# Cross attention: the eight pieces of the coming batch's keys and values, two in each of four steps instead of four in each of two

## The chip, the core and the metric

One Trainium2 chip, one core of it. The metric is the device time of the whole kernel in microseconds, the median of several runs. The core has five engines that run at the same time and meet through semaphores: TensorE (PE in the profile; its weight loads are PEld), VectorE (DVE), ScalarE (ACT), GpSimd (POOL) and SyncE (SP), which here only starts transfers.

## What is computed

A transformer of four layers on `x`, 8 batches of 256 tokens of width 128. Layers 0, 1 and 3 begin with a cross attention of 16 heads of width 8 to a context of 1601 tokens; layer 2 has another, windowed one. A feed-forward part or a mixture of experts follows in each layer. The change touches the three cross attentions alone:

```python
q = _split_heads(query @ Wq.T + bq)
k = _split_heads(key @ Wk.T + bk)
v = _split_heads(value @ Wv.T + bv)
scores = jnp.einsum('bhqd,bhkd->bhqk', q, k)
scores = scores * tau[:, :, None, None] + delta[:, None, None, :]
scores = scores / jnp.sqrt(jnp.asarray(DK, scores.dtype))
p_attn = jax.nn.softmax(scores, axis=-1)
x = jnp.einsum('bhqk,bhkd->bhqd', p_attn, v)
```

`key` and `value` are both the context of the batch (1601 x 128). All of it is in float32.

## The kernel before

**Steps and periods.** One attention is 32 steps: a step `s = b * 4 + g` does four heads (group `g`) of batch `b`. A step has 7 periods, `i` from 0 to 6; a period handles two chunks of 128 keys for the four heads (period 6 has the last 65 keys). In a period TensorE computes scores (`scores`, L589) into a ring of three PSUM banks, ScalarE takes each bank with an exponential (`exponentials`, L715) into `probs`, and TensorE multiplies the exponentials of the period before by the values (`values`, L607) into `o_ps`.

**Guards.** The softmax needs a row maximum ahead of the exponentials. For the step after, TensorE computes the scores a first time as 16 `guard` products (L574) that alternate between two pairs of PSUM banks, and VectorE reduces each to partial maxima (L761). Two guards stand in a period, three in periods 1 and 3 (`GUARD_SHARE`). In period 5 VectorE joins the maxima (L770), TensorE turns them (`turn_max`, L561), VectorE adds them to the queries (`shift`, L778).

**Side items.** Into this pattern other work is put, at the end of a period's instructions on TensorE and ScalarE, by `side_items(s, i)`: the queries `Q` of the step two ahead in period 2 (L534, taken by ScalarE at L693), the transpose `AT` of the finished attention of the batch before in period 4 of group 0, and the eight pieces of the next batch's keys and values. A key piece `K0` to `K3` is `wk` times 512 columns of the context tile `ctxT` (`K3` has only 65 columns; L525), taken by ScalarE into `kfull` (L673). A value piece `V0` to `V3` is four products of 128 keys each with `wv` (`V3` has one, of 65 keys; L528), taken into `vc` (L683, L685). Before, `K0` to `K3` stand in group 0 and `V0` to `V3` in group 1, each in periods 0, 1, 3 and 4 (`PIECES`). Groups 2 and 3 have no piece, and the last batch (`b` = 7) has none at all, since no batch follows it. `late_items` puts two items into the guard ring, `T` in period 2 and `WO` in period 5 of group 0. All side items take their PSUM bank from the same two rings, and the number of each in its ring is worked out ahead by `rings()`.

**What else hangs on the pieces.** When `V3` has been computed, SyncE may overwrite `ctxT` with the context of the batch after next (`load_context`, L466). When `K3` has been taken, GpSimd splits `kfull` into a high and a low part (`split_keys`, L871 and L873), SyncE writes them to `key_stacks` in HBM (`write_stacks`, L471) and reads them back, stacked four heads at a time, into `kst` of each group (`fill_stack`, L478), which must wait until the scores of the step that uses the old `kst` are done. When `V3` has been taken, GpSimd adds the bias and spreads the values into `vx`, one group at a time (`spread`, L847); between these it splits the queries (`split_queries`, L860 to L866). SyncE and GpSimd each work through one queue in the order in which the code is written.

**At the start of a step.** In period 0, TensorE finishes the step before (`values` of its period 6); ScalarE then copies `o_ps` away (`take_output`, L706), and only after that may TensorE begin the products of its own step with the values (L607), which it does in period 1.

Of the kernel before, what the change touches and what calls it, by code (L numbers as in the profile page):

```python
# [50 lines left out]
GUARD_SHARE = [2, 3, 2, 3, 2, 2, 2]  # L51
TURN = PERIODS - 2
AHEAD = sum(GUARD_SHARE[TURN:])
PIECES = [0, 1, 3, 4]
GUARD_HALF = [0, 1, 0, 1, 0, 1, 0, 1, 0, 0, 1, 0, 1, 1, 0, 1]
GUARDS = len(GUARD_HALF)
assert sum(GUARD_SHARE) == GUARDS == J // 2 * QT * len(RUNS) and sum(GUARD_HALF) * 2 == GUARDS
# [17 lines left out]
    return half, n % len(RUNS), n // len(RUNS)  # L75


def side_items(s, i):


    b, g = divmod(s, G)
    items = []
    if g < 2 and i in PIECES and b + 1 < B:
        items.append(f"{'KV'[g]}{PIECES.index(i)}")
    if g == 0 and i == 4 and b > 0:
        items.append("AT")
    if i == 2 and s + 2 < STEPS:
        items.append("Q")
    return items
# [298 lines left out]
def attention(nc, t, m, stack, layer):  # L388

    tag = f"L{layer}"  # L390
    with ExitStack() as ctx:
# [71 lines left out]
        @block.sync  # L463
        def _(sp):
            def load_context(b):
                sp.dma_start(ctxT[:, :], t["ctxT"][b]).then_inc(ctx_in, 16)  # L466

            def write_stacks(b):
                sp.wait_ge(klow_ready, b + 1)
                for part, half in enumerate((khigh, klow, khigh)):  # L470
                    sp.dma_start(stack[b, :, part * DK:(part + 1) * DK, :], half[:, :].bitcast(F32)).then_inc(stack_out, 16)  # L471

            def fill_stack(b, g):
                sp.wait_ge(stack_out, 48 * (b + 1))
                sp.wait_ge(m["rows_out"], ROWS_OUT)
                if b > 0:
                    sp.wait_ge(score_filled, last_score((b - 1) * G + g))
                sp.dma_start(kst[g][:, :].bitcast(F32),  # L478
                             stack[b, g * J:(g + 1) * J, :, :].rearrange("j r l -> (j r) l")).then_inc(kst_in[g], 16)

            sp.dma_start(wk[:, :], t[f"{tag}_WkT"]).then_inc(w_in, 16)
            sp.dma_start(bk[:, :], t[f"{tag}_xcond_bk"][:, None]).then_inc(w_in, 16)
            load_context(0)
            sp.dma_start(wq_in[:, :, :, :], t[f"{tag}_Wq_groups"]).then_inc(w_in, 16)
            sp.wait_ge(m["bq_out"], BQ_OUT)
            sp.dma_start(bq[:, :], m[f"bq{layer}"]).then_inc(w_in, 16)
            for name, where in (("Wv", wv), ("Wo", wo)):
                sp.dma_start(where[:, :], t[f"{tag}_{name}T"]).then_inc(w_in, 16)
            sp.dma_start(bv[:, :], t[f"{tag}_xcond_bv"][None, :].to_broadcast([P, D])).then_inc(w_in, 16)
            sp.dma_start(bo[:, :], t[f"{tag}_xcond_bo"][None, :].to_broadcast([P, D])).then_inc(w_in, 16)  # L490
            write_stacks(0)
            for g in range(G):
                fill_stack(0, g)
            sp.wait_ge(score_filled, SCORE_RING[-1, "V3"] + 1)
            load_context(1)
            for b in range(B - 1):
                write_stacks(b + 1)
                fill_stack(b + 1, 0)
                if b + 2 < B:
                    sp.wait_ge(score_filled, SCORE_RING[b * G + 1, "V3"] + 1)  # L500
                    load_context(b + 2)
                for g in range(1, G):
                    fill_stack(b + 1, g)
            sp.wait_ge(w_in, LOADS * 16)

        @block.tensor
        def _(pe):
# [118 lines left out]
            for s in range(STEPS):  # L626
                b, g = divmod(s, G)
                for i in range(PERIODS):
                    to, first, past = guards_in(s, i)
                    ks = list(range(first, past)) if to < STEPS else []  # L630
                    scores(s, i, 2)
                    for k in ks[0:1]:
                        guard(to, k)
                    s1, i1 = (s, i - 1) if i > 0 else (s - 1, PERIODS - 1)
                    if s1 >= 0:
                        values(s1, i1, 0)
                    s2, i2 = next_scores(s, i)
                    if s2 < STEPS:
                        scores(s2, i2, 0)
                    for k in ks[1:2]:  # L640
                        guard(to, k)
                    if s1 >= 0:
                        values(s1, i1, 1)
                    for name in side_items(s, i):
                        n = SCORE_RING[s, name]
                        if name == "Q":
                            queries(s + 2, n)
                        elif name == "AT":
                            turn_att(b - 1, n)
                        else:  # L650
                            keys_or_values(name, b + 1, n)
                    for k in ks[2:]:
                        guard(to, k)
                    if i == TURN and s + 1 < STEPS:
                        turn_max(s + 1, GUARD_RING[s + 1, "R"])
                    for name in late_items(s, i):
                        if name == "T":
                            turn_output(s - 1, GUARD_RING[s, "T"])
                        else:
                            project_out(b - 1, GUARD_RING[s, "WO"])  # L660
# [6 lines left out]
        def _(act):  # L667
# [62 lines left out]
            for s in range(STEPS):  # L730
                b = s // G
                for i in range(PERIODS):
                    for h in (2, 3):
                        exponentials(s, i, h)
                    s2, i2 = next_scores(s, i)
                    for h in (0, 1) if s2 < STEPS else ():
                        exponentials(s2, i2, h)
                    if i == 0 and s > 0:
                        take_output(s - 1)
                    for name in side_items(s, i):  # L740
                        n = SCORE_RING[s, name]
                        if name == "Q":
                            take_queries(s + 2, n)
                        elif name == "AT":
                            take_turned_att(b - 1, n)
                        elif name[0] == "K":
                            take_keys(int(name[1]), b + 1, n)
                        else:
                            take_values(int(name[1]), b + 1, n)
            take_output(STEPS - 1)  # L750
            take_turned_att(B - 1, SCORE_RING[STEPS, "AT"])

# [86 lines left out]
        def _(pool):  # L839
            def spread(b, g):  # L840


                s = b * G + g
                pool.wait_ge(score_taken, SCORE_RING[(b - 1) * G + 1 if b else -1, "V3"] + 1)
                if b > 0:
                    pool.wait_ge(pv_done, pv_groups(s - G, PERIODS - 1))
                nc.gpsimd.tensor_tensor(vx[:, g * J:(g + 1) * J, :, 0:DK],  # L847
# [38 lines left out]
            for b in range(B):  # L886
# [3 lines left out]
                    split_keys(b + 1)  # L890
                split_queries(b * G + 3)
                if b + 1 < B:
                    spread(b + 1, 0)
                    split_queries(b * G + 4)
                    spread(b + 1, 1)
                    split_queries(b * G + 5)
                    spread(b + 1, 2)
# [1053 lines left out]
```

## Time and profile before

| | us |
|---|---|
| median of three runs | 3295.57 |
| lowest and highest of them | 3284.21, 3311.19 |
| the profiled execution, in all | 3263.96 |
| its span | 3262.2 |
| PE busy | 2777.9 (85%) |
| DVE busy | 2369.5 (73%) |
| ACT busy | 2019.7 (62%) |
| POOL busy | 694.6 (21%) |
| mean granted TensorE clock | 0.877 of full speed |

The three attentions lie at about 105 to 755, 898 to 1537 and 2375 to 3025 us of the span. A step boundary in what follows is the start of the third exponential of a step (its period 0), which is where ScalarE stands when TensorE turns to the new step. The profile's clock column gives the mean granted clock of a stretch, 1.00 being 2.4 GHz and 0.50 being 1.2 GHz; the clock has only these two levels, so 0.83 is a stretch that ran a third of its time at the lower one. Instructions of TensorE are pipelined, so a stretch that shows it busy throughout is not a proof that it could do nothing more.

### The profile page before, as it was taken

Reading aid. Unit: us, or ns where it says so; the run is one execution under the profiler, and the core shown is the slowest. Engines: PE = TensorE matmul, PEld = TensorE weight load, DVE = VectorE, ACT = ScalarE, POOL = GpSimd, SP = SyncE. Lnnn points to the kernel's source line nnn. Section 1 sums busy time; section 2 is a strip of 40 time slices with the busy share of each in tenths; the row PEclk is TensorE's granted clock in tenths of the full one; section 3 lists DMA queues with packets and bytes.
Section 4 is the critical chain, followed back from the end, with each engine's and each line's share of the span. In section 5 each row is a group of like instructions: output and inputs, shape, how many; then the busy total and the mean of one; then the engine's idle time right before and its main releaser. Section 6 shows DMA issues by size and latency. Waiting matters only on the chain. (4 is left out here: it accounts for less than half of the span.)

```text
span 3262.2 us, 60779 instructions
## 1 busy us (share of the span) xinstructions
PE 2777.9 (85%) x22767; PEld 1535.5 (47%) x22770; DVE 2369.5 (73%) x3332; ACT 2019.7 (62%) x4011; POOL 694.6 (21%) x599
## 2 busy tenths in 40 slices
PE   1899999994499999998689966759599999999398
PEld 1444444442244444443467744535344444444266
DVE  2788878875588888886566656756588888885587
ACT  1578778874278778787345532225377877877254
POOL 2122222210322222220321112314312222220132
PEclk9899989985599999998799978968789999997599
DMA  5322222200222222220200011100222222220100
GB/s 142 111 82 91 79 76 92 72 12 7 97 75 89 79 85 83 82 72 2 66 13 1 1 45 59 60 30 2 97 72 82 82 82 82 82 72 11 41 1 13
DMA packets 56017, 197.52 MB, mean 61 GB/s; under 512 B 6901, under 2 KB 26237, under 8 KB 55733
## 3 DMA queue, kind: packets, MB, share of 16 engines
q1 hardware_dynamic: 55732, 193.73, 18.2%
q8 instruction: 178, 2.92, 0.4%
q14 instruction: 107, 0.87, 0.1%
HBM read 127.09 MB, written 66.63 MB: 59 GB/s over the span
## 5 line engine op out<-in xcount | busy, mean ns | idle before, releaser
L761 DVE TENSOR_REDUCE L_partmax<-L_guard 128x2 f32<-128x804 f32 x1536 | 1480.4, 994 | 316.8 <-PE L_guard L574 284.5
L715 ACT ACTIVATE L_probs<-L_score 128x512 f32<-128x512 f32 (+1 forms) x2688 | 1364.1, 565 | 395.9 <-PE L_score L589 387.2
L607 PE MATMUL L_o_ps<-L_probs,L_vx 128*32 128x256 f32 (+1 forms) x9984 | 858.1, 418 | 15.9 <-issue 15.6
L589 PE MATMUL L_score<-L_qs,L_kst 32*128 32x256 f32 (+1 forms) x4992 | 778.0, 348 | 15.2 <-ACT L_probs L715 15.2
L574 PE MATMUL L_guard<-L_kst,L_qg 32*128 32x402 f32 x3072 | 694.3, 470 | 55.8 <-DMA L_kst<-key_stacks 41.7
L589 PEld LDWEIGHTS L_score<-L_qs,L_kst 32*128 32x128 f32 (+1 forms) x4992 | 490.9, 191 | 474.8 <-ACT L_probs L715 206.5
L574 PEld LDWEIGHTS L_guard<-L_kst,L_qg 32*128 32x128 f32 x3072 | 293.8, 195 | 194.6 <-DVE L_partmax L761 84.0
L607 PEld LDWEIGHTS L_o_ps<-L_probs,L_vx 128*32 128x32 f32 (+1 forms) x9984 | 205.0, 111 | 236.5 <-issue 137.2
L1459 ACT ACTIVATE e_gated<-e_g_ps 128x512 f32<-128x512 f32 x224 | 133.9, 598 | 262.2 <-PE e_g_ps L1371 261.9
L860 POOL CAST L_tqh<-L_tq 128x256 fp32r<-128x256 f32 x96 | 38.8, 405 | 1184.3 <-ACT L_tq L693 1183.9
L1526 DVE TENSOR_TENSOR e_hid<-e_gated,e_l_ps 128x512 f32<-128x512 f32 x224 | 154.2, 688 | 150.9 <-PE e_l_ps L1371 143.7
L1512 DVE TENSOR_TENSOR e_hid_low<-e_hid,e_hid_high 128x512 fp32r<-128x512 f32 x224 | 221.5, 989 | 15.5 <-ACT e_hid_high L1445 15.2
L1485 POOL TENSOR_TENSOR e_xc_low<-e_xc,e_xc_high 128x512 fp32r<-128x512 f32 x96 | 126.1, 1314 | 381.1 <-ACT e_xc_high L1439 380.4
L847 POOL TENSOR_TENSOR L_vx<-L_vc,L_bv 128x416 f32<-128x416 f32 x96 | 102.2, 1068 | 234.7 <-PE L_o_ps L607 154.3
L1445 ACT ACTIVATE e_hid_high<-e_hid 128x512 fp32r<-128x512 f32 x224 | 139.4, 622 | 1.9 <-DVE e_hid L1526 1.9
L525 PE MATMUL L_score<-L_ctxT,L_wk 128*128 128x512 f32 x192 | 99.6, 612 | 45.6 <-DMA L_bo<-in_L_xcond_bo 45.6
L1369 PE MATMUL e_y_ps<-e_hid_high,e_w_high 128*128 128x512 f32 x224 | 102.2, 456 | 31.4 <-DVE e_hid_low L1512 30.9
L673 ACT ACTIVATE L_kfull<-L_score,L_bk 128x512 f32<-128x512 f32 x96 | 57.0, 597 | 91.7 <-PE L_score L525 90.0
L1311 POOL TENSOR_TENSOR e_w_low<-e_w_stage,e_w_high 128x1536 fp32r<-128x1536 f32 (+2 forms) x24 | 50.2, 2094 | 272.7 <-ACT e_w_high L1307 271.9
L786 DVE RECIPROCAL L_rcp<-L_guard 128x8 f32<-128x8 f32 x96 | 19.9, 208 | 113.1 <-PE L_guard L554 113.1
L1369 PE MATMUL e_l_ps<-e_xc_high,e_w_high 128*128 128x512 f32 x224 | 92.9, 415 | 2.9 <-POOL e_xc_low L1485 2.9
L862 POOL TENSOR_SCALAR L_tqm<-L_tqh,low_rows 128x256 f32<-128x256 f32 x96 | 93.0, 969 | 9.7
(335 smaller groups left out, 3257.4 us busy)
## 6 DMA issues: line engine op xcount, KB each, us to landing
L_kst<-key_stacks SPq DMA_DIRECT2D x96, 800.5 KB, 4.4
key_stacks<-L_khigh SPq DMA_DIRECT2D x48, 800.5 KB, 6.3
L_ctxT<-in_ctxT SPq DMA_DIRECT2D x24, 800.5 KB, 4.6
key_stacks<-L_klow SPq DMA_DIRECT2D x24, 800.5 KB, 7.5
w_ctxT<-in_ctxT SPq DMA_DIRECT2D x8, 800.5 KB, 6.5
e_w_stage<-in_L_experts SPq DMA_DIRECT2D x8, 768.0 KB, 4.3
w_ctxn<-in_ctx SPq DMA_DIRECT2D x8, 768.0 KB
key_stacks<-ones_line SPq DMA_DIRECT2D x6, 800.5 KB
```

The lines of the kernel that those rows point to most:

```text
L574: last = nc.tensor.matmul(ps[:, 512 * a:512 * a + RUN], qg[s % 2][rows, q * P:(q + 1) * P], kst[g][rows, RUNS[run]:RUNS[run] + RUN], start ...
L589: done = nc.tensor.matmul(ps[0:chunk_rows(c), (c - 2 * i) * S:(c - 2 * i + 1) * S], kst[s % G][rows, keys(c)], qs[s % 2][rows, :], start=T ...
L607: last = nc.tensor.matmul(o_ps[32 * j:32 * j + 32, 0:S], vx[0:rows, g * J + j, c, :], probs[place][0:rows, c % 2, :], start=c == 0, stop=c ...
L715: nc.scalar.activation(probs[unit % PROBS][0:rows, :, :].rearrange("p c q -> p (c q)")[:, 0:wide], score_ps[n % SBANKS][0:rows, 0:wide], A ...
L761: nc.vector.tensor_reduce(partmax[:, q, 2 * half:2 * half + 2, run], bank(n)[:, :].rearrange("p (a w) -> p a w", a=2)[:, :, 0:RUN], axis=A ...
L847: nc.gpsimd.tensor_tensor(vx[:, g * J:(g + 1) * J, :, 0:DK], vc[:, :, g * ROWS:(g + 1) * ROWS].rearrange("p c (j e) -> p j c e", e=DK), bv ...
L1369: nc.tensor.matmul(out, w[0], x[0], start=start, stop=False)
L1445: nc.scalar.activation(hid_high[v % BUFS][:, :], hid[v % 2][:, :], ACT.Copy).then_inc(hid_high_ready, 1)
L1459: nc.scalar.activation(gated[v % 2][:, :], g_ps[v % 2][:, :], ACT.Silu).then_inc(silu_done, 1)
L1485: nc.gpsimd.tensor_tensor(xc_low[e % BUFS][:, :], xc[e % 2][:, :], xc_high[e % BUFS][:, :].bitcast(F32), ALU.subtract).then_inc(xc_low_rea ...
L1512: nc.vector.tensor_tensor(hid_low[v % BUFS][:, :], hid[v % 2][:, :], hid_high[v % BUFS][:, :].bitcast(F32), ALU.subtract).then_inc(hid_low ...
L1526: nc.vector.tensor_tensor(hid[v % 2][:, :], gated[v % 2][:, :], l_ps[v % 2][:, :], ALU.mult).then_inc(hid_ready, 1)
```

## The change

The pieces are put two into each step, in periods 0 and 4, for all four groups. Group 0 has `K2` and `K3` of the next batch, group 1 `V0` and `V1`, group 2 `V2` and `V3`, and group 3 `K0` and `K1` of the batch after next. In step 0 the four key pieces of batch 1 stay in periods 0, 1, 3 and 4, since no earlier step could have held two of them. SyncE loads the next context after `V3` in group 2 instead of group 1, behind `fill_stack` of group 1; GpSimd spreads groups 0 and 1 both after the fifth split of queries.

```diff
-PIECES = [0, 1, 3, 4]
+PIECES = [0, 4]
+FIRST_PIECES = [0, 1, 3, 4]
...
+def piece_batch(s):
+    b, g = divmod(s, G)
+    return b + 2 if g == G - 1 else b + 1
...
 def side_items(s, i):
     b, g = divmod(s, G)
     items = []
-    if g < 2 and i in PIECES and b + 1 < B:
-        items.append(f"{'KV'[g]}{PIECES.index(i)}")
+    if s == 0:
+        items += [f"K{FIRST_PIECES.index(i)}"] if i in FIRST_PIECES else []
+    elif i in PIECES and piece_batch(s) < B:
+        name, half = [("K", 2), ("V", 0), ("V", 2), ("K", 0)][g]
+        items.append(f"{name}{half + PIECES.index(i)}")
...
             for b in range(B - 1):
                 write_stacks(b + 1)
                 fill_stack(b + 1, 0)
+                fill_stack(b + 1, 1)
                 if b + 2 < B:
-                    sp.wait_ge(score_filled, SCORE_RING[b * G + 1, "V3"] + 1)
+                    sp.wait_ge(score_filled, SCORE_RING[b * G + 2, "V3"] + 1)
                     load_context(b + 2)
-                for g in range(1, G):
-                    fill_stack(b + 1, g)
+                fill_stack(b + 1, 2)
+                fill_stack(b + 1, 3)
...
                 s = b * G + g
-                pool.wait_ge(score_taken, SCORE_RING[(b - 1) * G + 1 if b else -1, "V3"] + 1)
+                pool.wait_ge(score_taken, SCORE_RING[(b - 1) * G + 2 if b else -1, "V3"] + 1)
...
                 split_queries(b * G + 3)
                 if b + 1 < B:
+                    split_queries(b * G + 4)
                     spread(b + 1, 0)
-                    split_queries(b * G + 4)
                     spread(b + 1, 1)
                     split_queries(b * G + 5)
                     spread(b + 1, 2)
```

In the two calls on TensorE and the two on ScalarE, `b + 1` becomes `piece_batch(s)`.

On TensorE, at the start of a group-2 step (the first one, batch 0), there stood before, from the step's first scores to its first product with the values (x4 is four matmuls; `L_score` a bank of the score ring):

```order
L589 MATMUL L_score<-L_qs,L_kst 128x256 x4
L574 MATMUL L_guard<-L_kst,L_qg 128x402 x2
L607 MATMUL L_o_ps<-L_probs,L_vx 32x256 x4
L589 MATMUL L_score<-L_qs,L_kst 128x256 x4
L574 MATMUL L_guard<-L_kst,L_qg 128x402 x2
L589 MATMUL L_score<-L_qs,L_kst 128x256 x4
L574 MATMUL L_guard<-L_kst,L_qg 128x402 x2
L607 MATMUL L_o_ps<-L_probs,L_vx 32x256 x4
```

and after the change, at the same place (the line numbers are 13 higher):

```order
L602 MATMUL L_score<-L_qs,L_kst 128x256 x4
L587 MATMUL L_guard<-L_kst,L_qg 128x402 x2
L620 MATMUL L_o_ps<-L_probs,L_vx 32x256 x4
L602 MATMUL L_score<-L_qs,L_kst 128x256 x4
L587 MATMUL L_guard<-L_kst,L_qg 128x402 x2
L541 MATMUL L_score<-L_wv,L_ctxT 128x128 x4
L602 MATMUL L_score<-L_qs,L_kst 128x256 x4
L587 MATMUL L_guard<-L_kst,L_qg 128x402 x2
L620 MATMUL L_o_ps<-L_probs,L_vx 32x256 x4
```

The value piece `V2` (L541) now stands between the last product of the step before and the scores of period 1; a group-3 step has the key piece `K0` at that place.

On SyncE, the transfers of batch 0 that prepare batch 1 and load the context of batch 2 stood before as:

```order
L471 DMA key_stacks<-L_khigh 16x8x1601
L471 DMA key_stacks<-L_klow 16x8x1601
L471 DMA key_stacks<-L_khigh 16x8x1601
L478 DMA L_kst<-key_stacks 128x1601
L466 DMA L_ctxT<-in_ctxT 128x1601
L478 DMA L_kst<-key_stacks 128x1601 x3
```

and now stand as:

```order
L483 DMA key_stacks<-L_khigh 16x8x1601
L483 DMA key_stacks<-L_klow 16x8x1601
L483 DMA key_stacks<-L_khigh 16x8x1601
L490 DMA L_kst<-key_stacks 128x1601 x2
L478 DMA L_ctxT<-in_ctxT 128x1601
L490 DMA L_kst<-key_stacks 128x1601 x2
```

The load of the context moved behind the second of the four fills.

## Rows read from the trace of the kernel before

**Rows 1.** The page: busy shares, then the granted clock by fortieths of the span.

```profile
PE 2777.9 (85%) x22767; PEld 1535.5 (47%) x22770; DVE 2369.5 (73%) x3332; ACT 2019.7 (62%) x4011; POOL 694.6 (21%) x599
PEclk9899989985599999998799978968789999997599
```

**Rows 2.** Busy time by stretch: one step each of groups 0, 1, 2, 3.

```profile
core 0: us, PE busy (x) PEld busy (x) DVE busy (x) ACT busy (x) POOL busy (x), PEclk, DMA share, GB/s
345.50:366.80 21.30, 21.14 (x209) 10.13 (x208) 16.86 (x22) 17.22 (x35) 8.24 (x6) 1.00 0.06 23
366.80:387.20 20.40, 20.40 (x227) 11.49 (x226) 16.56 (x22) 16.80 (x36) 3.12 (x4) 1.00 0.67 219
307.30:325.20 17.90, 17.35 (x201) 8.50 (x202) 16.30 (x22) 15.01 (x32) 3.08 (x4) 1.00 0.14 49
491.10:508.90 17.80, 17.24 (x197) 8.43 (x194) 16.26 (x22) 14.92 (x31) 3.08 (x4) 1.00 0.14 49
```

**Rows 3.** Timeline, PE, where a group-2 step (no piece) starts.

```profile
307.33 0.64 PE L607 MATMUL L_o_ps<-L_probs,L_vx 65*32 65x256 f32 x8
...
308.12 0.73 PE L589 MATMUL L_score<-L_qs,L_kst 32*128 32x256 f32 x3
309.08 0.38 PE L589 MATMUL L_score<-L_qs,L_kst 32*128 32x256 f32 x2 [0.23 <-ACT L_probs L715]
...
309.89 0.64 PE L607 MATMUL L_o_ps<-L_probs,L_vx 128*32 128x256 f32 x8 [0.31 <-issue]
```

**Rows 4.** Timeline, ACT, the same place.

```profile
306.75 2.77 ACT L715 ACTIVATE L_probs<-L_score 128x512 f32<-128x512 f32 x5
309.40 0.39 ACT L706 ACTIVATE L_osb<-L_o_ps 128x256 f32<-128x256 f32 x1
```

**Rows 5.** Timeline, PE, where a group-1 step (V0 in period 0) starts.

```profile
366.82 0.64 PE L607 MATMUL L_o_ps<-L_probs,L_vx 65*32 65x256 f32 x8
...
367.96 1.16 PE L528 MATMUL L_score<-L_wv,L_ctxT 128*128 128x128 f32 x8
369.05 0.39 PE L589 MATMUL L_score<-L_qs,L_kst 32*128 32x256 f32 x2
```

**Rows 6.** Busy time by stretch, around a group-2 start at 387.2.

```profile
380.40:387.20 6.80, 6.80 (x80) 3.24 (x81) 6.38 (x9) 5.13 (x13) 1.07 (x1) 1.00 0.56 173
387.20:389.60 2.40, 1.98 (x21) 0.96 (x20) 2.10 (x3) 2.38 (x6) 0.00 (x0) 1.00 0.47 192
389.60:392.00 2.40, 2.27 (x22) 0.89 (x22) 1.56 (x2) 1.75 (x5) 0.00 (x0) 0.61 0.03 7
392.00:396.40 4.40, 4.40 (x35) 1.92 (x32) 3.22 (x4) 2.51 (x5) 0.00 (x0) 0.50 0.00 0
```

**Rows 7.** Busy time by stretch: groups 0 and 1, first and last of batches 1 to 6.

```profile
184.80:226.50 41.70, 41.55 (x434) 21.61 (x432) 33.44 (x43) 34.02 (x70) 11.34 (x10) 1.00 0.36 119
...
587.20:628.90 41.70, 41.55 (x431) 21.62 (x428) 33.44 (x44) 34.03 (x70) 11.34 (x10) 1.00 0.31 98
```

**Rows 8.** Busy time by stretch: groups 2 and 3 of batches 0 to 6, attention one, with sum.

```profile
149.10:184.70 35.60, 34.48 (x391) 16.91 (x388) 32.52 (x43) 29.79 (x61) 6.16 (x8) 1.00 0.14 49
...
387.20:427.80 40.60, 39.47 (x390) 18.36 (x390) 32.94 (x42) 29.83 (x61) 6.14 (x8) 0.83 0.13 43
...
628.90:668.10 39.20, 38.08 (x392) 17.81 (x388) 33.01 (x43) 29.91 (x61) 6.15 (x8) 0.87 0.13 45
sum 268.60, PE 260.77 PEld 123.23 DVE 229.52 ACT 208.91 POOL 43.08; mean PE 37.25 PEld 17.60 DVE 32.79 ACT 29.84 POOL 6.15
```

**Rows 9.** The same for the second and the third attention: batch 6 and sum.

```profile
1424.50:1461.00 36.50, 35.38 (x389) 16.85 (x388) 32.62 (x42) 29.74 (x60) 6.16 (x8) 0.95 0.14 48
sum 268.10, PE 260.25 PEld 122.76 DVE 229.52 ACT 208.81 POOL 43.08; mean PE 37.18 PEld 17.54 DVE 32.79 ACT 29.83 POOL 6.15
...
2898.80:2937.90 39.10, 37.97 (x391) 17.81 (x388) 32.92 (x43) 29.81 (x61) 6.14 (x8) 0.87 0.14 45
sum 268.40, PE 260.55 PEld 123.16 DVE 229.40 ACT 208.73 POOL 43.06; mean PE 37.22 PEld 17.59 DVE 32.77 ACT 29.82 POOL 6.15
```

**Rows 10.** Busy time by stretch: the last batch (no pieces) of each attention.

```profile
668.10:752.40 84.30, 82.35 (x737) 36.49 (x734) 46.63 (x64) 58.03 (x119) 5.16 (x7) 0.74 0.02 7
1461.00:1534.40 73.40, 70.39 (x741) 33.48 (x736) 46.20 (x65) 58.31 (x119) 5.15 (x7) 0.93 0.02 8
2937.90:3022.20 84.30, 82.37 (x739) 36.28 (x734) 46.68 (x64) 58.03 (x118) 5.17 (x7) 0.74 0.02 7
```

**Rows 11.** Timeline, PE then SP queue: V3 at 381.50, and transfers behind it.

```profile
381.50 0.43 PE L528 MATMUL L_score<-L_wv,L_ctxT 128*65 128x128 f32 x2
...
381.96 0.34 SPq L466 DMA_DIRECT2D L_ctxT<-in_ctxT  x1
384.81 40.85 SPq L478 DMA_DIRECT2D L_kst<-key_stacks  x3
```

**Rows 12.** DMA issues on the page (KB each, median us to landing); tile L_ctxT.

```profile
L_ctxT<-in_ctxT SPq DMA_DIRECT2D x24, 800.5 KB, 4.6
...
DMA to landing us min/median/max: 4.1/4.6/18.2
```

More of the change, by code:

```diff
@@ L650, in _ @@
                         else:
-                            keys_or_values(name, b + 1, n)
+                            keys_or_values(name, piece_batch(s), n)
                     for k in ks[2:]:
@@ L746, in _ @@
                         elif name[0] == "K":
-                            take_keys(int(name[1]), b + 1, n)
+                            take_keys(int(name[1]), piece_batch(s), n)
                         else:
-                            take_values(int(name[1]), b + 1, n)
+                            take_values(int(name[1]), piece_batch(s), n)
             take_output(STEPS - 1)
```

## The prediction

> **What bounds the kernel now.** I read the page first, then the busy times by stretch of single attention steps, then the timeline of TensorE and ScalarE at a step's start, then the granted clock around it. TensorE is busy for 85% of the span, more than any other engine [rows 1], but that mean mixes three attentions with other stages, and the change touches the attentions alone. In a step of group 0 or 1, those with four pieces, TensorE is busy for 21.14 of 21.30 and 20.40 of 20.40 us, while VectorE has 16.9 and 16.6 and ScalarE 17.2 and 16.8 [rows 2]. TensorE sets the pace there. In steps of groups 2 and 3, which have no piece, the step takes 17.9 and 17.8 us and TensorE is busy for 17.35 and 17.24 [rows 2], so about 0.55 us is idle. The timeline says where. At the start of the step TensorE waits 0.23 us for an exponential and then 0.31 us ahead of the first product with the values [rows 3]; the latter is put down to nothing, but it stands right behind ScalarE's copy of `o_ps` at 309.40, 0.39 us long, which that product must wait for [rows 4]. Period 6 of a step is short, so TensorE runs into the next step ahead of ScalarE. In a group-1 step the same place holds `V0`, 1.1 us long from 367.96, and the next matmul at 369.05 starts with no idle time before it [rows 5].
>
> The second thing to see is the clock. Ahead of a group-2 start TensorE is busy for all of 6.80 us at 1.00. In the first 2.40 us of the step it is busy for 1.98. Within the next 2.40 us the clock falls (0.61 on average) and it is then 0.50, the 1.2 GHz level, for 4.4 us [rows 6]. Groups 0 and 1 show 1.00 in each of the six pairs of batches 1 to 6, 41.70 us every time [rows 7]. The seven pairs of group-2 and group-3 steps in batches 0 to 6 take from 35.60 us at a clock of 1.00 up to 40.60 us at 0.83 [rows 8], with the same count of matmuls to within two (x391 and x390): the difference is the clock.
>
> The Trainium skill has such a case (TensorE: Matmul & The Clock Gate, section "A second HAM failure mode: psum-queue depth-cycling"): short idle moments between groups of matmuls that cycle through PSUM banks make the clock swing between its levels. The trace agrees as far as it goes, with 0.23 and 0.31 us of idle time ahead of a fall.
>
> **The change, part by part.** It adds and removes no arithmetic: 8 pieces per batch before and after, the same instructions on TensorE and ScalarE.
>
> 1. *Two pieces leave periods 1 and 3 of groups 0 and 1.* The saving is TensorE time, since TensorE is busy throughout there. A group-1 step is 20.40 us; less the 17.35 us that TensorE works in a bare step, three full pieces and `V3` occupy 3.05 us, or about 1.0 us for a full piece.
>
> 2. *They return in periods 0 and 4 of the other steps.* Again about 1.0 us of TensorE each. Part 1 and this one cancel in TensorE's work; what does not cancel is the idle time that a piece covers. So at full clock a batch goes from the sum of its four steps, 77.4 us, to TensorE's busy time in them, 76.13 [rows 2], of which 0.16 us is idle time in group 0 that may stay: about 1.1 us, or 0.55 us for each group-2 or group-3 step that gets a piece in period 0. These are group 2 of batches 0 to 6 and group 3 of batches 0 to 5 (batch 6 has no batch 8 to prepare): 13 steps, three times, 39 x 0.55 = **21.5 us**. I take this value because the piece in period 0 is longer (1.1 us) than both waits together (0.54 us), and ScalarE does its copy ahead of taking the piece. Bounds: a full piece in period 4 is not in the trace. It may hide up to 0.5 us more, if that period has slack as period 0 has, or not hide at all; the busy figures give no slack there, so I take none. With 39 full pieces arriving in period 4 (`V1` seven times, `K1` six times, in three attentions) the far end is 39 x 0.5 = 20 us more gain. On the other side, the idle time may stay in full: 0.
>
> 3. *The clock.* With the idle time gone, the falls that follow it should go. Their cost in the profile: the 21 pairs sum to 268.60 + 268.10 + 268.40 = 805.1 us [rows 8, 9]; at full clock they would take 21 x 35.6 = 747.6, so 57.5 us. The last step of batch 6 keeps its idle time. Its pairs lose 3.6, 0.9 and 3.5 us [rows 8, 9]; I leave half of that, 4.0 us. Gain **53.5 us**. Bounds: 0 and 57.5.
>
> 4. *The last batch* of each attention has no pieces before or after. It takes 84.30 us at a clock of 0.74 in two attentions and 73.40 at 0.93 in one [rows 10], by how the falls happen to come. The change shifts when it starts, so each may land anywhere between: I take 0, with -22 us (both long ones become short) and +11 (the short one becomes long) as ends.
>
> 5. *SyncE's context load.* `V3` moves from group 1 to group 2, so the load that waits for it has only periods 5 and 6 and part of period 0 until `K0` in group 3 reads it; before, it had two steps. `V3` ends at 381.93, the load is issued at 381.96 [rows 11] and lands 4.6 us later in the median [rows 12], at 386.6. A piece in the next step's period 0 starts 1.16 us after the boundary (367.96 less 366.8) [rows 5], which here is 387.2 + 1.16 = 388.4. The margin is 1.8 us. The fill issued at 384.81 already overlapped this load before. Cost 0; queued behind the load on SyncE are the fills of groups 2 and 3, which wait for the end of scores in groups 2 and 3 anyway. The fill of group 1, now ahead of the load, waits for the scores of group 1, long over by then.
>
> 6. *GpSimd* is busy for 3.1 to 8.2 us of a step [rows 2]. Its spreads of groups 0 and 1 come one step later and still a step ahead of their use. `K3` stays in period 4 of group 0, so splitting and writing the keys keeps its time. *ScalarE* has 1.8 us more in group 1 than in a bare step for its four pieces [rows 2], so two cost it about 1 us: 16 us in steps of about 19. Cost 0; the cover is TensorE, which needs longer.
>
> Sum: 21.5 + 53.5 = 75.0 us. Against the profile's own total, 3263.96 - 75.0 = 3189.0 us (span 3187.2). The median of the runs shown is 31.6 us above the profiled execution, and the profile is below all three. Taking the difference as it is, 3295.57 - 75.0 = **3220.6 us**.
>
> **The rivals.**
>
> *The idle time goes, the falls stay.* Falls would then depend on something other than the wait, such as the lean scores with few rows in use; only 21.5 us is gained: 3274.1 us. Against it: the 12 steps of groups 0 and 1 in batches 1 to 6 have the same lean periods 2, 5 and 6 and show 1.00 [rows 7]. The skill's table of advice on the same page ("Why this matters for your kernels") warns only of much longer idle gaps than these; by that, covering them would leave the clock where it is, and this rival would be the outcome. The trace speaks against that rule, with falls behind 0.55 us. Chance 0.09.
>
> *The falls spread, and it gets slower.* Groups 0 and 1 now hold dense pieces (128 rows in use, where scores use 32) in periods 0, 1, 3 and 4; afterwards they have them in 0 and 4 only, as all steps do. If it is density in periods 1 to 3 that keeps the clock up, all 84 steps of batches 0 to 6 lose what the 42 lose now, 57.5 / 42 = 1.37 us each: 57.5 more, less 21.5, so 3331.6 us. It decides as soon as groups 0 and 1 lose more than (21.5 + 53.5) / 42 = 1.8 us a step, with groups 2 and 3 cured. Against it: in bare steps the fall begins within the first 4.8 us [rows 6], not later. Chance 0.05.
>
> *`K0` waits for its context.* Each of the 18 group-3 steps with `K0` would stall by what the landing exceeds 1.8 us of margin, and a stall could bring a fall of its own, about 2.5 us by the rows (38.1 against 35.6 would be one such). With a stall of 1 us that is 18 x 3.5 = 63 us given back: 3284 us. It makes the kernel slower from a stall of 1.7 us, a landing of 8.1 us. The longest landing in the trace, 18.2 us [rows 12], is the first load of all, behind other transfers. Chance 0.04.
>
> *It does nothing measurable*, because the wait moves to another place of period 1 (ScalarE copies `o_ps` late, since the piece takes its bank in between): 3295 us. Group 1 shows the contrary [rows 5]. Chance 0.04.
>
> **How the numbers follow.** The forecast has 0.78. Its own range is 3185 (the 31.6 us that the runs have over the profile being falls too, and going with the rest, and a little of the last batches) to 3250 (half of the 57.5 us stay). Leaving all rivals out would leave out more than 2 in 10, so the range reaches to the first rival: 3185 to 3278. About 1%, or 33 us, can be told from no change here. Faster by over 1% means below 3262.6: the forecast and a mild case of the late context, 0.80. Within 1%: the first rival, the fourth and some of the third, 0.13. Slower: 0.07.
>
> **What would show it.** Busy time by stretch: group-2 and group-3 steps at about 18.4 and 19.3 us, with TensorE busy throughout and a clock of 1.00; group 1 at 19.3 and group 0 at 19.4. In the timeline no idle time ahead of the matmul behind the piece in period 0. No wait of L538 for a transfer of `L_ctxT`. The mean clock above 0.877. The forecast is wrong if groups 0 and 1 show clocks below 1.00, if TensorE still waits in period 1, or if `K0` waits in group 3.

## The result

| | before | after |
|---|---|---|
| median, first set of runs (4 each) | 3303.38 us | 3200.50 us |
| lowest to highest | 3284.21 to 3324.19 | 3189.76 to 3203.97 |
| median, another chip (11 and 6 runs) | 3270.01 us | 3188.70 us |
| profiled execution, in all | 3263.96 us | 3203.97 us |
| its span | 3262.2 us | 3202.1 us |

The ratio of after to before is 0.968, with a 95% interval of 0.961 to 0.975; on the second chip it is 0.974 (0.970 to 0.978). Ratios and intervals, here and below, come from the single runs and not from the two medians, so they can differ from the quotient of the medians by about 0.005 at most. The four runs before are the three of the table ahead of the prediction and one more, of 3324.19 us. The kernel became 81 to 103 us faster in the runs and 60 us in the two profiled executions. Forecast were 75 us less and 3220.6 us.

The page of the changed kernel, its busy shares and the granted clock by fortieths, against [rows 1]:

```profile
PE 2737.4 (85%) x22770; PEld 1519.9 (47%) x22770; DVE 2361.6 (74%) x3332; ACT 2012.5 (63%) x4011; POOL 694.7 (22%) x599
PEclk9899999975599999996699988877879999998599
```

The mean busy share of TensorE did not move: busy time and span shrank together. The steps tell more. Busy time by stretch of one batch, groups 0, 1, 2, 3 in turn (us of the stretch, then busy us and count of PE, PEld, DVE, ACT, POOL, then clock, DMA share, GB/s):

```profile
338.00:357.50 19.50, 19.28 (x209) 9.51 (x212) 16.72 (x22) 16.00 (x34) 8.23 (x6) 1.00 0.07 27
357.50:376.60 19.10, 19.04 (x215) 10.19 (x217) 16.40 (x21) 15.87 (x33) 2.05 (x3) 1.00 0.59 192
376.60:395.10 18.50, 18.45 (x205) 9.46 (x204) 16.33 (x21) 15.53 (x32) 4.14 (x5) 1.00 0.26 86
395.10:414.40 19.30, 19.24 (x205) 8.94 (x206) 16.41 (x21) 16.11 (x34) 3.08 (x4) 1.00 0.14 49
```

Against [rows 2], the 0.55 us of idle time in groups 2 and 3 is 0.05 or 0.06 now. The steps were forecast at 19.4, 19.3, 18.4 and 19.3 us. The pairs of groups 2 and 3 of the first attention, batch 0, batch 6 and the sum of all seven, against [rows 8]:

```profile
147.40:185.20 37.80, 37.68 (x405) 18.39 (x403) 32.74 (x42) 31.62 (x65) 7.21 (x9) 1.00 0.19 64
...
605.80:644.60 38.80, 38.18 (x402) 18.69 (x403) 32.80 (x42) 30.46 (x63) 7.21 (x9) 0.91 0.14 45
sum 265.60, PE 264.28 PEld 129.06 DVE 229.22 ACT 220.32 POOL 50.56; mean PE 37.75 PEld 18.44 DVE 32.75 ACT 31.47 POOL 7.22
```

The first six pairs take 37.8 us each at a clock of 1.00, where before they ran from 35.6 to 40.6 us. Each of the six holds four pieces more than before, and the seven together are still 3.0 us shorter. Only batch 6, whose group 3 has no piece, falls below 1.00. The start of the group-2 step at 376.6, on the timelines of TensorE and ScalarE, against [rows 3, 4]:

```profile
376.56 0.64 PE L620 MATMUL L_o_ps<-L_probs,L_vx 65*32 65x256 f32 x8
...
377.70 1.16 PE L541 MATMUL L_score<-L_wv,L_ctxT 128*128 128x128 f32 x8
378.79 0.39 PE L602 MATMUL L_score<-L_qs,L_kst 32*128 32x256 f32 x2
...
379.23 0.64 PE L620 MATMUL L_o_ps<-L_probs,L_vx 128*32 128x256 f32 x8
```

```profile
378.63 0.39 ACT L719 ACTIVATE L_osb<-L_o_ps 128x256 f32<-128x256 f32 x1
```

`V2` fills the place, ScalarE's copy of `o_ps` is done at 379.02, and the product at 379.23 starts with no idle time noted before it.

The whole traces say the same. Leaving out the first step of each attention, the clock fell in the kernel before in 26 of the 42 steps of groups 2 and 3 of batches 0 to 6, each time 2.5 to 3.7 us behind the step's boundary, and in none of the 39 of groups 0 and 1. The other 16 bare steps had the same idle time and kept 2.4 GHz, so the idle time is not followed by a fall each time. After the change it fell in 2 of the 81 steps, both the bare last step of batch 6.

### The profile page after: what moved, and what is told of

Same layout as the page of the kernel before. It is cut to its first block and busy times, and to the rows that moved or that the text cites. A ratio compares the mean times of both kernels' runs of the same rounds, so it can differ in the third digit from the quotient of the medians.

```text
span 3202.1 us, 60782 instructions
## 1 busy us (share of the span) xinstructions
PE 2737.4 (85%) x22770; PEld 1519.9 (47%) x22770; DVE 2361.6 (74%) x3332; ACT 2012.5 (63%) x4011; POOL 694.7 (22%) x599
## 3 DMA queue, kind: packets, MB, share of 16 engines
q1 hardware_dynamic: 55732, 193.73, 18.4%
## 5 line engine op out<-in xcount | busy, mean ns | idle before, releaser
L620 PE MATMUL L_o_ps<-L_probs,L_vx 128*32 128x256 f32 (+1 forms) x9984 | 831.9, 407 | 4.1 <-issue 4.1
L602 PE MATMUL L_score<-L_qs,L_kst 32*128 32x256 f32 (+1 forms) x4992 | 756.7, 340 | 6.8 <-ACT L_probs L728 6.5
L587 PE MATMUL L_guard<-L_kst,L_qg 32*128 32x402 f32 x3072 | 707.2, 461 | 59.5 <-DMA L_kst<-key_stacks 41.7
L602 PEld LDWEIGHTS L_score<-L_qs,L_kst 32*128 32x128 f32 (+1 forms) x4992 | 470.0, 186 | 468.4 <-ACT L_probs L728 222.3
L873 POOL CAST L_tqh<-L_tq 128x256 fp32r<-128x256 f32 x96 | 38.6, 402 | 1128.0 <-ACT L_tq L706 1127.6
```

The source lines that it names most:

```text
L587: last = nc.tensor.matmul(ps[:, 512 * a:512 * a + RUN], qg[s % 2][rows, q * P:(q + 1) * P], kst[g][rows, RUNS[run]:RUNS[run] + RUN], start ...
L602: done = nc.tensor.matmul(ps[0:chunk_rows(c), (c - 2 * i) * S:(c - 2 * i + 1) * S], kst[s % G][rows, keys(c)], qs[s % 2][rows, :], start=T ...
L620: last = nc.tensor.matmul(o_ps[32 * j:32 * j + 32, 0:S], vx[0:rows, g * J + j, c, :], probs[place][0:rows, c % 2, :], start=c == 0, stop=c ...
```

## Where the 60 us of the two profiles went

The stretches of batches 0 to 6 in the three attentions, and the stage between the second and the third attention. Before:

```profile
106.00:668.10 562.10, 553.13 (x5699) 274.51 (x5696) 462.80 (x591) 446.68 (x901) 121.43 (x125) 0.94 0.25 81
898.30:1461.10 562.80, 553.80 (x5702) 274.08 (x5699) 462.82 (x591) 446.87 (x902) 121.45 (x125) 0.94 0.25 81
2375.80:2938.00 562.20, 553.21 (x5704) 274.61 (x5700) 462.87 (x591) 446.77 (x902) 121.41 (x125) 0.94 0.25 81
1534.40:2375.80 841.40, 623.21 (x2401) 430.44 (x2401) 541.34 (x839) 330.99 (x612) 206.15 (x117) 0.84 0.11 36
```

After:

```profile
106.40:644.60 538.20, 534.94 (x5703) 267.22 (x5701) 460.41 (x591) 444.31 (x902) 121.47 (x125) 0.99 0.25 85
876.00:1416.10 540.10, 536.84 (x5703) 267.39 (x5704) 460.47 (x591) 444.42 (x902) 121.60 (x125) 0.98 0.26 84
2346.90:2883.40 536.50, 533.27 (x5703) 266.65 (x5704) 460.22 (x591) 444.28 (x902) 121.62 (x125) 0.99 0.26 85
1501.40:2346.90 845.50, 627.87 (x2407) 434.35 (x2403) 540.99 (x839) 331.23 (x614) 206.12 (x117) 0.83 0.11 36
```

Batches 0 to 6 went from 1687.1 to 1614.8 us, 72.3 us less. The last batches, which the change does not touch, after (against [rows 10]):

```profile
644.60:729.60 85.00, 82.52 (x736) 36.11 (x734) 46.47 (x63) 58.15 (x117) 5.16 (x7) 0.72 0.02 6
1416.10:1501.40 85.30, 83.22 (x734) 36.62 (x734) 46.77 (x63) 57.93 (x117) 5.16 (x7) 0.72 0.02 7
2883.40:2962.20 78.80, 76.44 (x735) 34.93 (x734) 46.20 (x63) 57.85 (x117) 5.16 (x7) 0.83 0.02 7
```

They sum to 249.1 us where before they had 242.0: 7.1 us given back. The long stage between, of which no instruction changed, took 4.1 us longer at a clock of 0.83 instead of 0.84. That leaves about 1 us for the rest of the span.

The runs gained more than the profiles, 103 against 60 us, mainly because the profiled execution of before was a lucky one: it lies 39 us under the median of its set and below every run of it. That of the changed kernel is the slowest of its own four, 3.5 us over their median. On the second chip eleven runs of the kernel before lie between 3263.37 us at a mean clock of 0.877 and 3298.72 us at 0.862, and between them the time rises as the clock goes down. Six runs of the changed kernel lie between 3187.68 and 3200.05.

## The experiments

The kernel before had a median of 3268.51 us on the chip of four experiments (pieces in periods 1 and 4, the clock alone, the context loaded later, a cover for the last batch) and 3270.01 us on the chip of the other four. The changed kernel itself has no runs beside the first four. Where one of their times is set against it, I reckon it at 0.974 x 3268.51 = 3183.5 us; the interval of that ratio makes this 3171 to 3197 us, so a difference of under 13 us from it says nothing. The sums of batches 0 to 6 are compared across chips as well, since parts at a steady clock repeat to a tenth of a microsecond.

**The changed kernel again.** No edit.

> The changed kernel itself, for a time on the same chip as the other kernels of this set and a second trace. If the mechanism is right, the parts that held no idle time repeat to 0.1 us (a batch of 1 to 5 at 76.1 us and a clock of 1.00), and only the first step and the last five of each attention differ from the first trace, by up to 15 us an attention. Ratio to the kernel before: 0.97, within 0.965 to 0.98.

Measured 3188.70 us, ratio 0.974. Batches 0 to 6 took 540.0, 536.7 and 538.2 us, 1614.9 in sum, against 1614.8 in the first trace. The last batches:

```profile
645.30:717.40 72.10, 69.03 (x737) 33.17 (x736) 46.16 (x64) 58.26 (x118) 5.18 (x7) 0.95 0.02 7
1399.00:1478.20 79.20, 77.02 (x735) 34.69 (x734) 46.37 (x63) 58.02 (x118) 5.17 (x7) 0.81 0.02 7
2860.30:2945.30 85.00, 82.51 (x735) 36.05 (x734) 46.47 (x63) 58.06 (x117) 5.17 (x7) 0.72 0.02 6
```

The same instructions take 72, 79 and 85 us in one execution, and the clock goes with it. The three sum to 236.3 us, 5.7 less than in the kernel before where the first trace had 7.1 more. The unchanged last batch is what now scatters.

**The same spread, nothing in period 0.**

```diff
-PIECES = [0, 4]
+PIECES = [1, 4]
```

> The changed kernel with the pieces in periods 1 and 4 instead of 0 and 4 (step 0 keeps its four in 0, 1, 3, 4). Same spread over the four groups, but nothing in period 0. Theory (the piece covers the idle time of period 0, and that idle time is what the falls of the clock follow): every step of batches 0 to 6 but the first, 27 an attention, is idle for 0.2 to 0.55 us at its start again, and clocks below 1.00 appear in groups 0 and 1 too; at 1.37 us of loss and 0.3 to 0.5 us of idle time for 26 steps x 3 that is 130 to 145 us over the changed kernel, so slower than the kernel before (about 3330 to 3345 us). Rival (spreading the pieces is what counts, two dense pieces a step keep the clock up): within 10 us a attention of the changed kernel, clocks of 1.00 in batches 1 to 6, at most 3230 us. In between, falls only where the piece in period 1 comes too late: 3230 to 3300 us.

Measured 3332.11 us, ratio to before 1.021 (1.015 to 1.027): slower than the kernel before, and 149 us over the 3183.5 us reckoned for the changed kernel. Batches 0 to 6 of the first attention, stretches of groups 0, 1, 2 and 3 of one batch, then the timeline of TensorE at the start of the group-1 step:

```profile
106.50:687.70 581.20, 565.81 (x5701) 278.07 (x5698) 462.84 (x591) 445.48 (x902) 121.61 (x125) 0.93 0.23 78
355.10:376.60 21.50, 20.78 (x207) 9.96 (x204) 16.79 (x23) 15.97 (x34) 8.24 (x6) 0.92 0.07 26
376.60:396.40 19.80, 19.25 (x215) 10.25 (x210) 16.54 (x22) 15.92 (x33) 2.06 (x3) 1.00 0.56 184
396.40:418.20 21.80, 21.23 (x211) 10.65 (x210) 16.44 (x22) 15.75 (x34) 4.14 (x5) 0.84 0.23 77
418.20:438.00 19.80, 19.24 (x203) 8.93 (x206) 16.50 (x21) 16.09 (x33) 3.08 (x4) 1.00 0.13 47
```

```profile
378.40 0.38 PE L602 MATMUL L_score<-L_qs,L_kst 32*128 32x256 f32 x2 [0.24 <-ACT L_probs L728]
379.22 0.64 PE L620 MATMUL L_o_ps<-L_probs,L_vx 128*32 128x256 f32 x8 [0.31 <-issue]
```

The two waits of [rows 3] are back in a step that has pieces, and the clock falls in steps of groups 0 and 2 here. Over the trace it falls in all groups, as the theory had it: in 29 of the 39 steps of groups 0 and 1, which never fell before, and in 25 of the 42 of groups 2 and 3 (first steps left out). Batches 0 to 6 took 581.2, 590.9 and 590.9 us, 148 us more in sum than in the changed kernel, as the runs say. Spreading the pieces evenly is not what helps; the wait in period 0 must be covered.

**The same with the second piece in period 1.**

```diff
-PIECES = [0, 4]
+PIECES = [0, 1]
```

> The changed kernel with the second piece in period 1 instead of 4. Theory (only the cover in period 0 matters, elsewhere a piece costs its TensorE time wherever it stands): steps of the same length as in the changed kernel within 0.2 us, clocks of 1.00 in batches 1 to 6, the whole within 10 us of it. Rival (period 4 has slack that period 1 has not): each of the 39 full second pieces costs up to 0.5 us more, 10 to 20 us over the changed kernel.

Measured 3195.77 us, ratio 0.974 (0.968 to 0.979), the same as the changed kernel. The four groups of one batch:

```profile
338.50:358.00 19.50, 19.35 (x207) 9.70 (x204) 16.78 (x23) 16.02 (x34) 8.18 (x6) 1.00 0.17 49
358.00:377.20 19.20, 19.19 (x213) 10.31 (x210) 16.40 (x22) 15.92 (x33) 2.06 (x3) 1.00 0.49 170
377.20:395.60 18.40, 18.39 (x207) 9.63 (x204) 16.35 (x22) 15.63 (x33) 4.11 (x5) 1.00 0.26 87
395.60:414.80 19.20, 19.19 (x201) 8.98 (x198) 16.35 (x22) 16.04 (x33) 3.09 (x4) 1.00 0.14 48
```

No step differs by more than 0.1 us. A piece costs its TensorE time in period 1 as in period 4, also where three guards stand.

**The clock alone.** The kernel before, with nothing moved, and an unused matmul in period 0 of groups 2 and 3. It is an item `F` of the score ring, of which ScalarE takes 8 columns into a spare tile; the output does not depend on it.

```diff
 def side_items(s, i):
...
+    if i == 0 and g >= 2 and b + 1 < B:
+        items.append("F")
...
+            def filler(n):
+                nc.tensor.matmul(score_bank(n)[:, 0:512], wk[:, :], wq[:, 0:4, :], start=True, stop=True).then_inc(score_filled, 1)
```

> The kernel before, pieces in periods 0, 1, 3 and 4 of groups 0 and 1 as they were, with an extra item in period 0 of groups 2 and 3 of batches 0 to 6: a matmul of 128 x 128 by 512 columns into a bank of the score ring, of which ScalarE takes 8 columns and which nobody uses. It does the work of a full key piece twice over in 42 steps and moves nothing. Theory: the falls go in groups 2 and 3 (57.5 us in the profile), the clock there is 1.00, and each step pays about 1.0 us for the matmul less 0.55 us that it covers, 0.45 x 42 = 19 us: about 38 us below the kernel before, group-2 and group-3 steps of 18.3 us. Rival (the arrangement of the pieces in periods 1 and 3 matters to the clock or the pace): the extra work only costs, 19 us or more above the kernel before.

Measured 3214.01 us, ratio to before 0.984 (0.980 to 0.987): 54 us faster by adding work, where 38 us were expected. Batches 0 to 6 of each attention, then one step each of groups 2 and 3:

```profile
106.00:651.90 545.90, 543.78 (x5730) 271.75 (x5727) 461.17 (x591) 449.38 (x916) 121.62 (x125) 0.99 0.25 83
885.20:1431.80 546.60, 544.48 (x5727) 271.65 (x5724) 461.14 (x591) 449.45 (x915) 121.62 (x125) 0.99 0.25 83
2363.20:2909.80 546.60, 544.49 (x5727) 271.70 (x5724) 461.09 (x591) 449.52 (x915) 121.62 (x125) 0.99 0.25 83
382.60:400.60 18.00, 17.93 (x198) 8.59 (x197) 16.29 (x21) 15.07 (x32) 3.08 (x4) 1.00 0.14 46
400.60:418.60 18.00, 17.92 (x199) 8.60 (x196) 16.27 (x21) 15.09 (x32) 3.09 (x4) 1.00 0.15 52
```

Their sum is 1639.1 us, 48.0 less than before and 24.3 more than in the changed kernel. With the 42 x 0.15 = 6.3 us that the filler costs, that is about 54 of the 57.5 us that the clock had cost. That splits the gain: the clock comes back by covering the idle time, with the pieces where they were. The filler cost 0.15 us a step (18.0 against 17.85), not 0.45 as expected: a step with it is shorter than its parts, so some of what TensorE shows as busy elsewhere gave way.

**The same cover with 32 rows of the array.**

```diff
-                nc.tensor.matmul(score_bank(n)[:, 0:512], wk[:, :], wq[:, 0:4, :], start=True, stop=True).then_inc(score_filled, 1)
+                nc.tensor.matmul(score_bank(n)[:, 0:512], wk[0:32, :], wq[0:32, 0:4, :], start=True, stop=True).then_inc(score_filled, 1)
```

> The kernel before with the same unused item in period 0 of groups 2 and 3 as the run with a 128-row filler of 512 columns, but using 32 rows of the array instead of 128. TensorE is as busy in time, with a quarter of the array. Tells idle time from sparse work. If it is TensorE's idle time that the falls follow: clock 1.00 in groups 2 and 3, steps of 18.0 us, the same time as with the 128-row filler. If the amount of array in use counts: falls return in part of the 42 steps, step pairs between 36 and 40 us, 20 to 50 us slower than with the 128-row filler. I lean to the second, 0.6.

Measured 3241.68 us, ratio 0.986 (0.980 to 0.992), which does not differ clearly from the filler of 128 rows (0.980 to 0.987 there). The four runs scatter widely, from 3210.85 us at a mean clock of 0.901, the clock of most runs with 128 rows, to 3256.70 us at 0.881, which is the profiled one. That profiled execution shows falls in 6 of the 42 steps, where the other shows none and the kernel before 26; batches 0 to 6 sum to 1656.0 us, 16.9 more than with 128 rows. One of the falls, by stretch and on TensorE's timeline:

```profile
298.00:305.10 7.10, 7.10 (x84) 3.53 (x84) 6.63 (x9) 5.46 (x14) 1.08 (x1) 1.00 0.64 205
305.10:307.00 1.90, 1.90 (x17) 0.90 (x16) 1.77 (x2) 1.88 (x4) 0.00 (x0) 1.00 0.63 263
307.00:309.00 2.00, 2.00 (x19) 0.73 (x19) 1.22 (x2) 1.61 (x5) 0.00 (x0) 0.61 0.00 0
```

```profile
306.13 1.12 PE L540 MATMUL L_score<-L_wq,L_wk 32*128 32x512 f32 x2
```

TensorE was busy all the time before the clock fell here. The same holds for the other five: none has idle time of more than 0.02 us in the 6.9 us before its fall. So covering the idle time is what removes most falls, but the clock has also fallen behind stretches without any, in which every matmul at the step's start used only 32 rows or 32 columns of the array. That full rows keep the clock where 32 do not rests on one trace of each, and the runs do not settle it.

**The context loaded later.**

```diff
+                fill_stack(b + 1, 2)
                 if b + 2 < B:
                     sp.wait_ge(score_filled, SCORE_RING[b * G + 2, "V3"] + 1)
                     load_context(b + 2)
-                fill_stack(b + 1, 2)
                 fill_stack(b + 1, 3)
```

> The changed kernel with SyncE's load of the next context moved behind the fill of group 2, which waits for the scores of group 2 to end. Prices the margin of the context: the load is issued 2.85 us later than before. Theory: margin 1.8 us, so K0 waits 1.0 to 1.5 us in group 3, 18 times; 18 to 27 us for the wait, and up to 2.5 us more for each where the clock falls behind it: 20 to 70 us slower than the changed kernel, with a wait of L538 for the transfer of L_ctxT. Rival (the margin is wider than I read it): within 5 us of the changed kernel and no such wait.

Measured 3319.35 us, ratio to before 1.016 (1.012 to 1.020), 136 us over the 3183.5 us reckoned for the changed kernel here, about twice what was expected at the most. From the page's list of transfers (KB, us to landing), from the instructions of the line of `K0` (us and times that TensorE sat idle), and one group-3 step:

```profile
L_ctxT<-in_ctxT SPq DMA_DIRECT2D x24, 800.5 KB, 6.0
```

```profile
  DMA L_ctxT<-in_ctxT: 54.7, 18
```

```profile
416.20:439.70 23.50, 20.51 (x205) 9.33 (x206) 16.41 (x21) 16.38 (x34) 3.07 (x4) 0.93 0.21 79
```

`K0` waits in all 18 steps, 3.0 us each and not 1.0 to 1.5: the load now starts right behind a fill of the same 800 KB, and lands 6.0 us after its issue instead of 4.4. The issue itself comes 2.0 us ahead of the step's end (414.24 against 416.2) where it came 5.4 ahead in the changed kernel, 3.4 us later. That and the 1.6 us of the landing, less the margin of 2.1 us worked out below, give 2.9 us. The rest is clock: this step takes 23.5 us where it had 19.3, and the 18 of them lie between 22.5 and 27.9. Batches 0 to 6 sum to 1728.4 us, 113.6 more than in the changed kernel, of which 54.7 are the waits.

**A cover for the last batch.** The changed kernel, with the item `F` of 256 columns in period 0 of the last five steps, which have no pieces.

```diff
+    if i == 0 and s >= STEPS - 5:
+        items.append("F")
```

> The changed kernel with an extra item in period 0 of the last five steps of each attention (the last step of batch 6 and the last batch, which have no pieces): a matmul of 128 x 128 by 256 columns, about 0.45 us, taken as 8 columns by ScalarE and unused. Theory: the idle time at these steps' starts is covered and the falls behind it go; steps 27 to 30 come to 17.9 us each but for the sides of group 0, and the last batch from 79 to 85 us in the changed kernel's profile to 70 to 74; 20 to 35 us less than the changed kernel in all. The last step may still fall, since it has no guards and its matmuls are sparse. Rival (in the last batch the sparse work itself, not the idle time, lets the clock fall): no gain, or 2 us lost.

Measured 3168.12 us, ratio to before 0.969 (0.965 to 0.973), which is 15 us under 3183.5: less than the 20 to 35 expected, and hardly more than that figure is uncertain by. The trace is clearer. Its last batches:

```profile
643.00:719.70 76.70, 76.09 (x745) 35.16 (x742) 45.93 (x64) 58.62 (x122) 5.17 (x7) 0.87 0.02 8
1404.10:1475.60 71.50, 70.24 (x747) 33.88 (x744) 46.05 (x64) 58.85 (x122) 5.17 (x7) 0.98 0.02 8
2852.90:2923.10 70.20, 68.90 (x747) 33.55 (x744) 46.00 (x65) 58.90 (x123) 5.16 (x7) 1.00 0.02 8
```

They sum to 218.4 us, 30.7 below the first trace of the changed kernel and 17.9 below the second. In the first attention the last step, which has no guards, still fell, and the last batch stayed at 76.7 us, over the 70 to 74 expected. This filler is shorter than the one of 512 columns and left about 0.1 us of idle time at a step's start. In two more steps the clock fell behind that.

**The cover where no guards stand.** The condition is extended, and the items are numbered by period.

```diff
-    if i == 0 and s >= STEPS - 5:
-        items.append("F")
+    if i == 0 and s >= STEPS - 5 or i in (2, 4) and s == STEPS - 1 or i == 6 and s == STEPS - 2:
+        items.append(f"F{i}")
```

> The changed kernel with the unused matmul of 128 x 128 by 256 columns in period 0 of the last five steps (as in the run before this set), and more of it where no guards stand: in period 6 of the last step but one and in periods 2 and 4 of the last. Theory: the last step was at 22.6 us in one attention and 16.1 in two with the first filler; with this one it is 16 to 17 us in all three, last batches of 70 to 73 us, and the kernel is 25 to 40 us below the changed one on the same chip. Rival: the added matmuls only cost, up to 0.5 us each, 5 us in all, and the falls of the last step stay.

Measured 3161.61 us, ratio to before 0.965 (0.961 to 0.968), 27 us below the changed kernel's 3188.70 on the same chip, as expected (25 to 40); the two intervals, 0.961 to 0.968 and 0.970 to 0.978, do not meet. Six runs lie between 3160.26 and 3165.65.

```profile
643.20:715.10 71.90, 70.59 (x754) 34.37 (x750) 46.04 (x65) 59.47 (x126) 5.17 (x7) 1.00 0.02 8
1396.40:1468.20 71.80, 70.54 (x753) 34.37 (x750) 45.98 (x64) 59.36 (x125) 5.17 (x7) 1.00 0.02 8
2853.60:2925.40 71.80, 70.56 (x753) 34.39 (x750) 45.94 (x64) 59.37 (x126) 5.17 (x7) 1.00 0.02 7
```

All three last batches run at 1.00 and agree to 0.1 us. They sum to 215.5 us, 20.8 below the changed kernel's second trace. This version beats both kernels; what it adds is work that nobody uses.

## Why the prediction was right

*The bound.* TensorE sets the pace, and its only idle time in a bare step is at the step's start. Shown: with a piece there it is gone, with the piece one period later both waits are back, to within 0.01 us.

*The idle time, 21.5 us.* At full clock groups 0 and 1 went from 41.7 to 38.6 us and groups 2 and 3 from 35.6 to 37.8 us, 0.9 us less for a batch where about 1.1 was forecast. Over all attentions, batches 0 to 6 gained 72.3 us. The pairs had lost 57.5 us to the clock. Of that, with 18.5 + 17.8 = 36.3 us for a pair of batch 6 at full clock, 38.8, 38.9 and 36.4 us measured there leave 5.2 us lost still, so 52.3 came back; the remaining 20.0 us are the idle time, 0.9 us of it differences in the first step. Read directly, TensorE's idle time in these batches went from 27.0 us before to 9.8 after, 17.2 less (length less busy time in the rows above), since steps of groups 0 and 1 are now idle for 0.22 and 0.06 us where they had 0.16 and none. So the term was 2 to 4 us too high. (In part 1 the 1.0 us of a full piece is 3.05 us over three with `V3` left out; `V3` takes 0.43 us where a full value piece takes 1.16, which makes it 0.9. The sum does not use it.)

*The clock, 53.5 us.* 52.3 us, as just said. That it is the cover and not the new arrangement is shown by the filler in the kernel before. The account of the fall was too simple in one respect: 16 bare steps kept the clock with the wait, and six steps with the filler of 32 rows lost it without one. The wait is what the change removed and what the falls mostly followed; the full condition stays open.

*The last batch, 0.* It cost 7.1 us in the first profile and gave 5.7 in the second, both inside the bounds of -22 to +11. The second trace shows that no better number was to be had: 72.1, 79.2 and 85.0 us for the same work.

*The context load, 0.* No wait for `L_ctxT` stands behind any piece in the changed kernel. Its timeline has, for TensorE and for SyncE's queue, against [rows 11]:

```profile
389.24 0.43 PE L541 MATMUL L_score<-L_wv,L_ctxT 128*65 128x128 f32 x2
...
396.24 1.13 PE L538 MATMUL L_score<-L_ctxT,L_wk 128*128 128x512 f32 x2
```

```profile
389.71 0.33 SPq L478 DMA_DIRECT2D L_ctxT<-in_ctxT  x1
```

`V3` ends at 389.67, the load is issued at 389.71 and lands in 4.4 us in the median, at 394.1, and `K0` starts at 396.24: the margin was 2.1 us, 1.8 were forecast. The 18 loads that a `K0` in group 3 reads landed in 4.1 to 5.6 us in this trace, so the margin was never used up. It was less safe than the prediction's third rival made it: besides the 18.2 us of the first load of all, one load in each attention before landed in 10 us, more than the 8.1 us at which that rival would have cost the whole gain. These three were issued ahead of the first step of their attentions, and so were the three of 10 us after the change, which no `K0` in group 3 reads. The late load shows that this margin matters. Its price was mis-sized in that run's expectation, which took the issue 2.85 us later (it was 3.4) and left out that the load takes longer behind another transfer.

*The second piece.* Taken as neither cheaper nor dearer in period 4: right, by the run with period 1.

*The rivals.* That the falls stay or spread is excluded for a dense piece in period 0: in neither trace of the changed kernel did the clock fall in a step that has one, and that includes the 39 steps of groups 0 and 1 with half of their pieces gone. That the wait moves elsewhere in period 1 is excluded by the timeline at 376.6. The table of advice in the Trainium skill (TensorE: Matmul & The Clock Gate, "Why this matters for your kernels") warns only of gaps much longer than these; by it, covering them would have left the clock where it was. The rows say otherwise: with 0.55 us of idle time covered, 26 falls became 2. The measurement decides.

*The size.* 75.0 us stood against 60.0 in the profiles and 81 and 103 in the two sets of runs. In the profile the forecast was 3189.0 us and 3203.97 came, 15.0 more: 7.1 in the last batches, 4.1 in the long stage between, 2.7 in batches 0 to 6 and about 1 in the rest. In the runs it was 3220.6 us and 3200.50 came, 20.1 less. The 31.6 us by which the runs lay over the profile were taken as fixed. So the two errors point opposite ways, and that the number came out within 1% is in part luck. The runs on the second chip, where time and mean clock go together, make it likely that much of those 31.6 us was falls, which went with the rest; none of the slower runs before was traced, so this is not shown.

## What to carry to other kernels

When work without a fixed place has to go somewhere, look first for the moment at which the pacing engine waits, and put a piece of it exactly there: one period beside it, the same work cost 149 us more in this kernel. Price such an idle moment with what the clock does behind it, here 2.5 times the wait itself (1.37 us lost a step for 0.55 us of wait). And check what the move does to the slack of the transfer that feeds the piece.

## What was not expected of the hardware

An unused matmul of 1.1 us in 42 steps made a kernel 54 us faster. With 32 rows in place of 128 over the same time, the clock fell in 6 of 42 steps of the one trace, although TensorE shows no idle time ahead of it; the other 36 stayed at 2.4 GHz. What exactly separates them was not tried. And the filler's step took 0.15 us longer than the bare one, although it put a matmul of 1.1 us into 0.55 us of idle time.
